# Two up products moved to other PSUM banks, sums copied before the multiply, one more chunk sum, and a written-out order

### Which function is being tuned?

```python
dg, db = conditions @ down_gamma, conditions @ down_beta
ug, ub = conditions @ up_gamma, conditions @ up_beta
w_down = down_project[None, :, :] * dg[:, None, :] + db[:, None, :]
act = relu(einsum('bsd,bdh->bsh', x, w_down))
w_up = up_project[None, :, :] * ug[:, None, :] + ub[:, None, :]
up = einsum('bsh,bhd->bsd', act, w_up)
return x + (up + x)
```

### What does the change do?

- The up products of the last two pairs are written to other PSUM tiles, `xT_ps` and `down_ps`, and wait for the last read of these instead of for an earlier pair's buffer.
- The sum of act is copied by ScalarE as soon as the up product is there, and VectorE's multiply in place waits for that copy. Before, the copy waited for the multiply.
- Group five (the sixth, of two pairs) joins the groups whose two chunks GpSimd adds before the row sum, so that TensorE makes half as many matmuls for it.
- The orders of the four engines are written out, with several moves: GpSimd's first chunk sum ahead of its first `add_down`, its first `add_ub` ahead of the fourth chunk sum, and its last two `add_down` ahead of the last four `add_ub`; the first up product on TensorE behind `ub_rows`; on VectorE the last multiplies and additions alternate.

```diff
@@ -15,7 +15,6 @@
 DC = D // P
 HALF = P // 2
 SIZES = (1, 1, 1, 1, 2, 2, 2, 2, 2, 1, 1)
-FILL = 4
 NG = len(SIZES)
 FIRST = [sum(SIZES[:g]) for g in range(NG + 1)]
 MAXP = max(SIZES)
@@ -23,7 +22,10 @@
 LAST = NP - 1
 WARM = 6
 UB_SLOTS = 8
-SUMMED = (1, 2, 3, 4)
+SUMMED = (1, 2, 3, 4, 5)
+BY_DVE = (15,)
+BY_POOL = tuple(n for n in range(NP) if n not in BY_DVE)
+SUM_FIRST = tuple(range(NP))
 
 
 def adapter_kernel(nc, x, cond, down_project, down_gamma, down_beta,
@@ -112,7 +114,9 @@
 
         block = ctx.enter_context(nc.Block())
 
-        STEPS = range(NG + 1)
+        def up_home(n):
+            return xT_ps if n == LAST - 1 else down_ps if n == LAST else up_ps[:, n % 2]
+
         condT_cols = condT[:, :, :].rearrange("c b k -> c (b k)")
         condT_batches = condT[:, :, 0]
 
@@ -152,9 +156,9 @@
 
             def add_ub(n):
                 pool.wait_ge(resid_ready, n + 1)
-                pool.wait_ge(ub_part_ready, 2 * (n + 1))
+                pool.wait_ge(ub_part_ready, 2 * (BY_POOL.index(n) + 1))
                 tiles = tiles_of(n, 1)
-                nc.gpsimd.tensor_tensor(out_sb[:, tiles, :], out_sb[:, tiles, :], ub_part[:, n % UB_SLOTS],
+                nc.gpsimd.tensor_tensor(out_sb[:, tiles, :], out_sb[:, tiles, :], ub_part[:, BY_POOL.index(n) % UB_SLOTS],
                                         ALU.add).then_inc(out_ready, 1)
 
             def add_chunks(g):
@@ -165,29 +169,37 @@
                 nc.gpsimd.tensor_tensor(chunk_sum[:, g % 2, 0:cols], xT[:, g % 2, 0:cols],
                                         xT[:, g % 2, cols:2 * cols], ALU.add).then_inc(chunk_sum_ready, 1)
 
+            add_chunks(1)
             add_down(0)
-            add_chunks(1)
             add_down(1)
             add_chunks(2)
+            add_chunks(3)
             add_down(2)
-            add_chunks(3)
+            add_ub(0)
             add_chunks(4)
             add_down(3)
-            add_ub(0)
+            add_chunks(5)
             add_down(4)
             add_ub(1)
             add_ub(2)
             add_down(5)
             add_ub(3)
-            for s in range(FILL, NG - 4):
-                add_ub(FIRST[s])
-                add_down(s + 2)
-                add_ub(FIRST[s] + 1)
-            add_down(NG - 2)
-            add_ub(FIRST[NG - 4])
-            add_down(NG - 1)
-            for n in range(FIRST[NG - 4] + 1, LAST):
-                add_ub(n)
+            add_ub(4)
+            add_down(6)
+            add_ub(5)
+            add_ub(6)
+            add_down(7)
+            add_ub(7)
+            add_ub(8)
+            add_down(8)
+            add_ub(9)
+            add_ub(10)
+            add_down(9)
+            add_down(10)
+            add_ub(11)
+            add_ub(12)
+            add_ub(13)
+            add_ub(14)
 
         @block.scalar
         def _(act_e):
@@ -215,17 +227,21 @@
                                      down_sum[:, g % 2, 0:SIZES[g] * P], ACT.Relu).then_inc(act_ready, 1)
 
             def move_sum(n):
-                act_e.wait_ge(ug_part_ready, n + 1)
-                nc.scalar.activation(act_sum[:, n, :], up_ps[:, n % 2, :, D], ACT.Copy).then_inc(act_sum_ready, 1)
+                if n in SUM_FIRST:
+                    act_e.wait_ge(up_ps_ready, n + 1)
+                else:
+                    act_e.wait_ge(ug_part_ready, n + 1)
+                nc.scalar.activation(act_sum[:, n, :], up_home(n)[:, :, D], ACT.Copy).then_inc(act_sum_ready, 1)
 
             def scale_ub(n):
                 act_e.wait_ge(act_sum_ready, n + 1)
-                if n == 0:
+                i = BY_POOL.index(n)
+                if i == 0:
                     act_e.wait_ge(ub_ready, 1)
-                if n >= UB_SLOTS:
-                    act_e.wait_ge(out_ready, n - UB_SLOTS + 1)
+                if i >= UB_SLOTS:
+                    act_e.wait_ge(out_ready, i - UB_SLOTS + 1)
                 for j in range(2):
-                    nc.scalar.activation(ub_part[:, n % UB_SLOTS, j, :], ub[:, :], ACT.Copy,
+                    nc.scalar.activation(ub_part[:, i % UB_SLOTS, j, :], ub[:, :], ACT.Copy,
                                          scale=act_sum[:, n, j:j + 1]).then_inc(ub_part_ready, 1)
 
             move_xT(0)
@@ -235,44 +251,52 @@
             relu(1)
             move_sum(0)
             move_xT(3)
+            scale_ub(0)
+            move_xT(4)
+            move_sum(1)
             relu(2)
-            move_xT(4)
-            scale_ub(0)
-            move_sum(1)
+            scale_ub(1)
             move_xT(5)
             move_sum(2)
             relu(3)
-            scale_ub(1)
             scale_ub(2)
             move_sum(3)
+            scale_ub(3)
             relu(4)
             move_xT(6)
-            scale_ub(3)
-            for s in range(FILL, NG - 4):
-                first, second = FIRST[s], FIRST[s] + 1
-                move_sum(first)
-                scale_ub(first)
-                move_sum(second)
-                relu(s + 1)
-                move_xT(s + 3)
-                scale_ub(second)
-            first, second = FIRST[NG - 4], FIRST[NG - 4] + 1
-            move_sum(first)
-            move_xT(NG - 1)
-            move_sum(second)
-            relu(NG - 3)
-            scale_ub(first)
-            scale_ub(second)
-            relu(NG - 2)
-            first, second = FIRST[NG - 3], FIRST[NG - 3] + 1
-            move_sum(first)
-            move_sum(second)
-            relu(NG - 1)
-            scale_ub(first)
-            scale_ub(second)
-            move_sum(LAST - 1)
-            move_sum(LAST)
-            scale_ub(LAST - 1)
+            move_sum(4)
+            scale_ub(4)
+            move_sum(5)
+            move_xT(7)
+            relu(5)
+            scale_ub(5)
+            move_sum(6)
+            move_sum(7)
+            scale_ub(6)
+            relu(6)
+            move_xT(8)
+            scale_ub(7)
+            move_sum(8)
+            move_sum(9)
+            scale_ub(8)
+            relu(7)
+            scale_ub(9)
+            move_xT(9)
+            move_sum(10)
+            move_sum(11)
+            move_xT(10)
+            scale_ub(10)
+            relu(8)
+            scale_ub(11)
+            move_sum(12)
+            move_sum(13)
+            relu(9)
+            scale_ub(12)
+            move_sum(14)
+            relu(10)
+            scale_ub(13)
+            move_sum(15)
+            scale_ub(14)
             act_e.wait_ge(resid_ready, NP)
             act_e.dma_start(out_rows[:, tiles_of(LAST, 1), :], out_sb[:, tiles_of(LAST, 1), :]).then_inc(out_done, 16)
 
@@ -314,65 +338,78 @@
                 dve.wait_ge(up_ps_ready, n + 1)
                 if n == 0:
                     dve.wait_ge(ug_ready, 1)
-                block_ps = up_ps[:, n % 2, :, 0:D]
+                if n in SUM_FIRST:
+                    dve.wait_ge(act_sum_ready, n + 1)
+                block_ps = up_home(n)[:, :, 0:D]
                 nc.vector.tensor_tensor(block_ps, block_ps, ug[:, :].unsqueeze(1).to_broadcast([P, 2, D]),
                                         ALU.mult).then_inc(ug_part_ready, 1)
 
             def add_x(n):
                 dve.wait_ge(act_sum_ready, n + 1)
+                if n in BY_DVE:
+                    dve.wait_ge(ub_added, 2 * (BY_DVE.index(n) + 1))
+                elif n in SUM_FIRST:
+                    dve.wait_ge(ug_part_ready, n + 1)
                 tiles = tiles_of(n, 1)
                 nc.vector.scalar_tensor_tensor(out=out_sb[:, tiles, :], in0=x_sb[:, tiles, :], scalar=2.0,
-                                               in1=up_ps[:, n % 2, :, 0:D],
+                                               in1=up_home(n)[:, :, 0:D],
                                                op0=ALU.mult, op1=ALU.add).then_inc(resid_ready, 1)
 
             def add_ub(n):
                 dve.wait_ge(act_sum_ready, n + 1)
+                if n in SUM_FIRST:
+                    dve.wait_ge(ug_part_ready, n + 1)
                 for j in range(2):
-                    nc.vector.scalar_tensor_tensor(out=up_ps[:, n % 2, j, 0:D], in0=ub[:, :],
-                                                   scalar=act_sum[:, n, j:j + 1], in1=up_ps[:, n % 2, j, 0:D],
+                    nc.vector.scalar_tensor_tensor(out=up_home(n)[:, j, 0:D], in0=ub[:, :],
+                                                   scalar=act_sum[:, n, j:j + 1], in1=up_home(n)[:, j, 0:D],
                                                    op0=ALU.mult, op1=ALU.add).then_inc(ub_added, 1)
-                dve.wait_ge(ub_added, 2)
-
+
+            move_ug()
             scale_down(0)
-            move_ug()
             scale_down(1)
+            move_ub()
             multiply_ug(0)
-            move_ub()
+            scale_down(2)
             add_x(0)
-            scale_down(2)
             multiply_ug(1)
-            multiply_ug(2)
             scale_down(3)
             add_x(1)
+            multiply_ug(2)
+            scale_down(4)
             add_x(2)
```

(176 more changed lines are left out.)

### Where does the old version spend its time?

The page is one execution under the profiler, slowest core; times in us unless marked ns, Lnnn a source line. Parts: engine busy times, 40 slices in busy tenths (PEclk is TensorE's granted clock), DMA queues, the critical chain, the costliest instruction groups (busy, mean ns, idle before and its releaser), DMA issues.

```text
span 43.5 us, 1068 instructions
## 1 busy us (share of the span) xinstructions
PE 34.0 (78%) x377; PEld 23.7 (55%) x377; DVE 28.4 (65%) x52; ACT 26.9 (62%) x70; POOL 29.0 (67%) x36
## 2 busy tenths in 40 slices
PE   0999799998999999999999999999999509200000
PEld 0997485665686776557866866765878106000000
DVE  2000413339572868877998998989999897998000
ACT  0291505208329889789699799789699569480000
POOL 3200004608255898699999999899998997999100
PEclk9999999999999999999999999999999999985555
DMA  0388999999999970320750602901901910832992
GB/s 0 68 267 171 324 277 283 362 337 332 414 411 422 396 292 32 137 104 4 252 226 26 230 0 87 396 8 79 399 19 53 392 45 0 354 136 117 384 388 75
DMA packets 4262, 9.02 MB, mean 207 GB/s; under 512 B 992, under 2 KB 1440, under 8 KB 4256
## 3 DMA queue, kind: packets, MB, share of 16 engines
q1 hardware_dynamic: 3728, 8.49, 52.8%
q10 hardware_dynamic: 528, 0.46, 3.8%
HBM read 4.75 MB, written 4.19 MB: 206 GB/s over the span
## 4 chain that ended last, share of the span: by engine, by line
PE 70%; ACT 6%; POOL 5%; issue 3%; DVE 3%; POOLq 3%; ACTq 0%
PE down_ps L433 20%; PE up_ps L464 17%; PE down_ps L446 14%; PE xT_ps L416 11%; PE down_ps L382 7%; POOL out_sb L157 5%; ACT xT L206 4%; DVE up_ps L318 3%; POOLq L40 3%; ACT ub_part L228 2%; PE up_ps L387 1%; DVE warm_sb L281 0%; ACT act L214 0%; ACT act_sum L219 0%; POOLq L155 0%
## 5 line engine op out<-in xcount | busy, mean ns | idle before, releaser
L157 POOL TENSOR_TENSOR out_sb<-out_sb,ub_part 128x512 f32<-128x512 f32 x15 | 18.9, 1270 | 0.5 <-ACT ub_part L228 0.3
L228 ACT ACTIVATE ub_part<-ub,act_sum 128x256 f32<-128x256 f32 x30 | 13.2, 498 | 0.3 <-ACT act_sum L219 0.2
L150 POOL TENSOR_TENSOR down_sum<-scaled 128x128 f32<-128x128 f32 (+1 forms) x11 | 6.4, 578 | 9.4 <-DVE scaled L300 8.6
L206 ACT ACTIVATE xT<-xT_ps 128x512 f32<-128x512 f32 (+1 forms) x11 | 8.6, 784 | 6.0 <-PE xT_ps L416 6.0
L318 DVE TENSOR_TENSOR up_ps<-up_ps,ug 128x512 f32<-128x512 f32 x16 | 10.6, 695 | 1.9 <-PE up_ps L464 1.9
L324 DVE SCALAR_TENSOR_TENSOR out_sb<-x_sb,up_ps 128x512 f32<-128x512 f32 x16 | 10.8, 682 | 1.1 <-ACT act_sum L219 1.0
L464 PE MATMUL up_ps<-up_sb,act 64*128 64x257 f32 x64 | 9.8, 410 | 1.6 <-DVE out_sb L324 1.6
L433 PE MATMUL down_ps<-xT,dp_sb 128*64 128x128 f32 (+1 forms) x88 | 9.4, 333 | 0.6 <-ACT xT L206 0.5
L300 DVE TENSOR_TENSOR scaled<-down_ps,coef 128x256 f32<-128x256 f32 (+1 forms) x11 | 6.0, 542 | 3.4 <-PE down_ps L446 3.4
L464 PEld LDWEIGHTS up_ps<-up_sb,act 64*128 64x128 f32 x64 | 5.2, 185 | 4.8 <-ACT act L214 2.4
L433 PEld LDWEIGHTS down_ps<-xT,dp_sb 128*64 128x64 f32 x88 | 5.0, 136 | 3.1 <-issue 0.7
(11 more groups left out here) (24 smaller groups left out, 9.7 us busy)
## 6 DMA issues: line engine op xcount, KB each, us to landing
x_sb<-in_x SPq DMA_DIRECT2D x5, 512.0 KB, 7.6
out<-out_sb SPq DMA_DIRECT2D x5, 512.0 KB, 2.7
x_sb<-in_x SPq DMA_DIRECT2D x6, 256.0 KB, 4.5
out<-out_sb SPq DMA_DIRECT2D x5, 256.0 KB, 2.1
out<-out_sb ACTq DMA_DIRECT2D x1, 256.0 KB, 2.3
up_sb<-in_L_cond_up_project ACTq DMA_DIRECT2D x2, 64.0 KB, 3.7
up_cond<-in_L_cond_up_gamma SPq DMA_DIRECT2D x1, 128.0 KB, 4.1
up_cond<-in_L_cond_up_beta SPq DMA_DIRECT2D x1, 128.0 KB, 4.0
```

The costliest lines, as they stand in the source:

```text
L150: nc.gpsimd.tensor_tensor(down_sum[:, g % 2, 0:cols], scaled[:, g % 2, 0:cols], scaled[:, g % 2, cols:2 * cols], ALU.add).then_inc(down_su ...
L157: nc.gpsimd.tensor_tensor(out_sb[:, tiles, :], out_sb[:, tiles, :], ub_part[:, n % UB_SLOTS], ALU.add).then_inc(out_ready, 1)
L206: nc.scalar.activation(xT[:, g % 2, 0:2 * cols].rearrange("d (m r p) -> d r m p", r=2, p=HALF), xT_ps[:, :, 0:cols].rearrange("d r (m p) - ...
L228: nc.scalar.activation(ub_part[:, n % UB_SLOTS, j, :], ub[:, :], ACT.Copy, scale=act_sum[:, n, j:j + 1]).then_inc(ub_part_ready, 1)
```

### How long did it take before?

| | |
|---|---|
| time, median of 2 executions | 46.38 us (45.72 to 47.03) |
| the profiled execution's own time | 45.29 us |
| its span | 43.5 us |
| TensorE matmul busy | 34.0 us (78%) |
| GpSimd busy | 29.0 us (67%) |
| VectorE busy | 28.4 us (65%) |
| ScalarE busy | 26.9 us (62%) |

### What happened to the run time?

Run time went down by 3.1%.

The changed kernel is faster. Its time is 0.969 of that of the kernel before, 95% interval [0.963, 0.975]. Repeated on another occasion beside the experiments it took 0.970 [0.966, 0.974], about 43.9 us against 45.3, so about 1.4 us are gained.

What follows compares the result with a forecast made beforehand. The prediction took GpSimd's queue to set the end, with no engine free late on. Idling of 0.3 us and some 0.3 of earlier arrival, less 0.2 lost, made about -0.4 us from 46.38: 45.9 us, range 44.8 to 47.2.

Steps and rivals of the forecast that it cites:

- the wait for a bank was off the path: Last up products on TensorE: removing their 1.64 us wait for VectorE does not itself move the end.
- the gaps take the chunk sum almost exactly: GpSimd between 14 and 18 us: gaps of 0.64 and 0.62 us can take the new 1.28 us sum.
- I reckon 0.2 us net lost there: GpSimd's queue, full later on: the added chunk sum of group five costs 0.2 us net.
- I take this as even: Sum copied ahead: ScalarE scales sooner but VectorE's multiply waits for ScalarE; no net effect, neither side sized.
- 0.3 of earlier arrival: Work reaching the late stretch sooner: some 0.3 us gained.
- by about -0.4 us: End of the kernel: net move from idling and earlier arrival gained, less the chunk sum's loss.
- 0.3 us of idling given back: GpSimd before its last three additions: 0.31 us idle can be given back, about as much on VectorE.
- with the whole chunk sum of 1.28 us at the end: Strongest way to the other side: GpSimd's gaps don't take it, about 47.5 us; slower by over 2% had chance 0.16.

### Why was the prediction right in direction and wrong in size?

**The main cause.** The change takes 0.031 [0.025, 0.037] off the time, about 1.4 us, because the new orders of the lists and its three parts (the early copy of the sum of act, the extra banks, the new chunk sum) fit each other. The new orders alone made the kernel slower (1.075 of before), the three parts in the old orders too (1.090); the extra banks in the old orders, alone or with the chunk sum, left it where it was (1.000 and 0.999). Together they gave 0.969. What the orders and the early copy bring is an earlier GpSimd: its first addition to the output runs at 12.7 us and not at 15.9, and the down sum of group four at 16.9 and not at 17.8, although a chunk sum of 1.28 us now lies in between (times of after here and below, where no other profile is named, from a run with two of GpSimd's later additions cut, which took the same time as the changed kernel). Which of the moves in the four lists count stays open.

**Where the 1.3 us between the traces lie.** VectorE's multiply of the fourth-last pair starts at 33.20 us and not at 33.94: 0.74 us from earlier arrival. From there to the end of the last engine it takes 5.96 us (34.55 to 40.51 in the profile of the changed kernel) and not 6.49 (33.94 to 40.43): 0.53 us from a shorter tail.

The arrival has two sources. TensorE idles less early on: behind the same products as before it makes the row sum of group four at 15.52 us and not at 16.14. With the copy alone put back behind the multiply that row sum stands at 16.03, so most of this lead needs the early copy. The halved row sum of group five adds 0.43 us, and the up products behind it start at 18.62 us and not at 19.68; with the halving alone undone the kernel was 0.55 us slower. Some 0.3 us of the lead of 1.06 us is lost again before the multiply; what takes it stays open. In the tail VectorE now works almost without a gap, where before it idled 0.29 us and GpSimd ended 0.32 us behind it. The extra banks are a condition of this tail: with them alone undone the kernel took 1.038 of before.

**Right: the wait for a bank was off the path.** The prediction held that the 1.64 us for which TensorE's last up products waited for a bank did not set the end, which GpSimd's list set. In the old orders the extra banks alone gave 1.000, and GpSimd still idled 0.3 us before its last additions. The halved row sum beside them gave nothing either, because GpSimd's down sum came some 0.6 us later and TensorE waited 0.31 us for it.

**Right: the gaps take the chunk sum almost exactly.** The prediction had GpSimd's gaps in the kernel before, 1.26 us together, take the new chunk sum of 1.28 us. In the new order GpSimd would idle 1.30 us at that place without it.

**Wrong in size: "I reckon 0.2 us net lost there".** For the chunk sum the prediction took 0.2 us off the gain. It costs GpSimd nothing where it now stands, and on TensorE it brings what the row sum got shorter: with it alone undone the kernel took 0.982 of before and not 0.970, so it is worth 0.55 us gained.

**Wrong: "I take this as even", of the sum copied ahead of the multiply.** The prediction put the early copy at nothing, as ScalarE scales sooner and VectorE's multiply waits for the copy, and gave no number for either. With the copy alone put back behind the multiply the kernel took 1.070 of before, 4.6 us more than with it. In ScalarE's new list relu stands behind copies and scalings; where a copy waits 1.46 us for VectorE, relu starts 1.44 us after its input was there, and TensorE idles 0.88 us for it. In the old lists, with the banks and the chunk sum, the same early copy cost about 4.1 us (1.090 and not 0.999); there the multiply waits 8.1 us, in nine waits, for copies that stand behind scalings. So it is even in neither order, and its sign hangs on the list.

**Too small: "0.3 of earlier arrival", and an end moved "by about -0.4 us".** The prediction added 0.3 us of idling given back and 0.3 us of earlier arrival and took off the 0.2 us; the traces show 0.53 us in the tail, 0.74 us of arrival and no loss, 1.27 us in all. The arrival is the term most mis-sized: the prediction counted a row sum 0.43 us shorter, but not that TensorE would idle less before it. The prediction also held GpSimd to be what sets the end. For the changed kernel that is not borne out: with 2.1 us taken off GpSimd's middle it took the same time (0.969 [0.959, 0.978] of before), GpSimd idling the saved time away, and in the changed kernel's own profile VectorE ends last, 0.19 us behind GpSimd. GpSimd's last four additions, 5.00 us without a gap, were not shortened, so whether they would hold the end close behind VectorE stays open.

**The starting point.** The forecast of 45.9 us started from 46.38, where the kernel before usually takes about 45.3. Of the 2.0 us between 45.9 and the usual 43.9 after, 1.1 lie there and 0.9 in the terms. Two sums were slightly off besides: 46.38 less 0.4 is 45.98, not 45.9, and with the whole chunk sum of 1.28 us at the end it is 47.66, not about 47.5.

### What carries over to other kernels?

Where three or four engines are all nearly full, price a change on each list and ask which waits hold the lists together: one copy, ahead of a multiply or behind it, was worth 4.6 us here with one order of the lists and cost about 4.1 us with another, while 2.1 us less work on a full-looking engine gave nothing. Look for the gap into which new work falls before adding up busy time: 1.28 us more on GpSimd cost nothing in a gap of 1.30 us, and in another order made the next sum late enough to cancel the gain. Parts that are worthless or harmful one by one can pay together, so undo them from the finished kernel as well as adding them to the old one.

### What did the runs show of the hardware?

In the profile of the changed kernel some matmuls took up to about twice as long between 5.6 and 9.5 us, although the granted clock of that stretch reads 1.00. Eight matmul records of 128x128 took 1.12 us at 5.57 us and as many of the next group 0.68 us at 9.30 us, and two of 128x256 took 1.22 us where the kernel before has 0.70. What brings it on stays open.

With the banks undone, the last two up products, each after 1.74 us in which TensorE idled, took 0.84 and 1.23 us and not the 0.70 each of the changed kernel, and the granted clock of the stretch from 37 to 40.5 us was 0.56, near the lower of its two levels (1.2 of 2.4 GHz), against 0.95 in the changed kernel.

On GpSimd an addition of two 128x512 inputs took 1.27 us, on VectorE the fused multiply and add of the same size 0.68. The Trainium skill, GPSIMD Engine Reference, section "4.1 Engine selection", has two-input elementwise work about twice as slow on GpSimd; these rows agree (1.27 / 0.68 = 1.9).
